# elu + 1 in a linear-attention layer: a second ScalarE pass and one VectorE operation in place of two

## The diff under test

VectorE's minimum (`d_min`) goes. After the Exp, a second ScalarE activation reads the bank, takes the larger of the value and 0, and writes it back to the same bank. VectorE then does one operation: it adds 1 to the bank and takes the smaller of that and the Exp. It waits for the second activation (`a_relu`).

```diff
@@ phi, on VectorE
-                    e = esc[n % 4]
-                    dv.tensor_scalar(e[:, :], e[:, :], 1.0, None, ALU.min)._wait_ge(a_exp, n + 1).then_inc(d_min, 1)
-                    dv.scalar_tensor_tensor(dst, bank[:, :].rearrange("p (j t) -> p j t", t=CH), 0.0,
-                                            e[:, :].rearrange("p (j t) -> p j t", t=CH), ALU.max, ALU.add
-                                            )._wait_ge(d_min, n + 1).then_inc(d_phi, 1)
+
+                    dv.scalar_tensor_tensor(dst, bank[:, :].rearrange("p (j t) -> p j t", t=CH), 1.0,
+                                            esc[n % 4][:, :].rearrange("p (j t) -> p j t", t=CH), ALU.add, ALU.min
+                                            )._wait_ge(a_relu, n + 1).then_inc(d_phi, 1)
@@ exps, on ScalarE
                     ac.activation(esc[n % 4][:, :], bank[:, :], AF.Exp)._wait_ge(p_qk, n + 1).then_inc(a_exp, 1)
+                    ac.activation(bank[:, :], bank[:, :], AF.Relu)._wait_ge(a_exp, n + 1).then_inc(a_relu, 1)
```

More of the change, by code:

```diff
@@ L139, in build @@
         d_set, d_bn, d_agg, d_nmr = sem("d_set"), sem("d_bn"), sem("d_agg"), sem("d_nmr")
-        d_min, d_phi, d_mask = sem("d_min"), sem("d_phi"), sem("d_mask")
+        d_phi, d_mask = sem("d_phi"), sem("d_mask")
         d_den, d_rec, d_att, d_k, d_fin = sem("d_den"), sem("d_rec"), sem("d_att"), sem("d_k"), sem("d_fin")
         a_ln, a_rstd, a_xn, a_exp = sem("a_ln"), sem("a_rstd"), sem("a_xn"), sem("a_exp")
+        a_relu = sem("a_relu")
         a_v, a_sh, a_warm = sem("a_v"), sem("a_sh"), sem("a_warm")
```

## The program it belongs to

```python
xn = layernorm(x)
q, k, v = xn @ Wq.T, xn @ Wk.T, xn @ Wv.T          # 16 heads of 64
phi_q, phi_k = elu(q) + 1, elu(k) + 1              # elu(a) + 1 = max(a, 0) + min(exp(a), 1)
# causal linear attention, by head, over the tokens t:
S += outer(phi_k[t], v[t]);  z += phi_k[t]
out[t] = (phi_q[t] @ S) / (phi_q[t] . z + 1e-5)
y = x + out @ Wo.T + bo + ffn(xn)                  # ffn: a complex-valued linear map
```

## Where the time went without the edit

| what | value |
|---|---|
| three runs, us | 1507.16, 1312.53, 1529.42 |
| profiled execution, us: its own time, and its span (slowest core) | 1314.99, 1313.5 |
| TensorE matmuls busy | 1209.7 us, 92% of the span |
| VectorE busy | 817.0 us, 62% |
| ScalarE busy | 409.2 us, 31% |
| GpSimd busy | 311.9 us, 24% |
| line 515, minimum (256 times) | 103.5 us, mean 404 ns |
| line 516, sum (256 times) | mean 692 ns |
| line 599, Exp (256 times) | 152.1 us, mean 596 ns |
| loads of activation tables in the whole run | 1, 1.3 us (1283 ns) |

### Profiler output for the unedited kernel

One profiled execution on the slowest core, in us unless ns is written; L12 is line 12 of the kernel. 1 busy time (PEld: TensorE's weight loads), 2 busy tenths in 40 slices (PEclk: granted clock), 3 DMA queues, 4 the chain that ended last, 5 costly groups with the idle time before them and its releaser, 6 DMA issues.

```text
span 1313.5 us, 23153 instructions; the slowest of 8 cores (1304.3 to 1313.5 us)
## 1 busy us (share of the span) xinstructions
PE 1209.7 (92%) x8416; PEld 569.9 (43%) x8416; DVE 817.0 (62%) x1543; ACT 409.2 (31%) x706; POOL 311.9 (24%) x217
## 2 busy tenths in 40 slices
PE   0068899999999999999999999999999999999998
PEld 0023444444444444444444444444444444444444
DVE  3046666666676666766666666667666667755654
ACT  1033423333333333233333333332333233322221
POOL 9972111211121122112211211221122112211231
PEclk9989999999999999999999999999999999999999
DMA  9955464455545444744555465446535653433243
GB/s 194 179 144 102 97 129 115 121 142 129 110 124 145 120 118 125 132 120 117 140 129 111 123 145 129 115 119 143 127 104 134 130 114 107 110 104 83 72 137 113
DMA packets 234047, 162.58 MB, mean 124 GB/s; under 512 B 206288, under 2 KB 206416, under 8 KB 233424
## 3 DMA queue, kind: packets, MB, share of 16 engines
q1 hardware_dynamic: 231120, 152.70, 47.8%
q0 software_dynamic: 2816, 8.39, 3.9%
HBM read 85.56 MB, written 33.55 MB: 91 GB/s over the span
## 4 chain that ended last, share of the span: by engine, by line
PE 83%; DVE 5%; DMA 5%; ACT 3%; issue 3%; SPq 0%; ACTq 0%; DVEq 0%
PE G L319 30%; PE G L327 18%; PE G L341 15%; PE G L337 7%; PE K L351 4%; DMA xfm<-xn 4%; PE C L360 3%; DVE esc L515 2%; PE C L375 2%; PE C L370 2%; PE S L386 2%; ACT esc L599 1%; DVE phk L516 1%; ACT xn L632 1%; ACT sbf L617 1%
## 5 line engine op out<-in xcount | busy, mean ns | idle before, releaser
L515 DVE TENSOR_SCALAR esc<-esc 128x512 bf16<-128x512 bf16 x256 | 103.5, 404 | 388.5 <-ACT esc L599 388.5
L319 PE MATMUL G<-xfm,wk_sb 128*128 128x512 bf16 x1024 | 245.4, 384 | 81.5 <-DMA xfm<-xn 71.8
L599 ACT ACTIVATE esc<-G 128x512 bf16<-128x512 f32 x256 | 152.1, 596 | 379.3 <-PE G L319 378.0
L319 PE MATMUL G<-xfm,wq_sb 128*128 128x512 bf16 x1024 | 243.2, 381 | 10.9 <-DVE phk L516 7.7
L237 POOL TENSOR_TENSOR xd<-xfm 128x512 bf16<-128x512 bf16 x64 | 73.8, 1153 | 755.0 <-PE K L351 754.7
L327 PE MATMUL G<-wv_sb,xfm 128*128 128x512 bf16 x1024 | 244.4, 382 | 2.2 <-DVE res L550 2.2
L341 PE MATMUL G<-wo_sb,afm 128*128 128x512 bf16 x1024 | 241.9, 379 | 0.0
L241 POOL TENSOR_TENSOR res<-res,bias 128x1024 f32<-128x1024 f32 x64 | 150.6, 2352 | 211.5 <-DMA res<-x 211.5
L319 PEld LDWEIGHTS G<-xfm,wk_sb 128*128 128x128 bf16 x1024 | 97.3, 99 | 203.6 <-issue 96.6
L525 DVE TENSOR_TENSOR sc<-C,mask 128x1024 bf16<-128x1024 f32 x128 | 155.5, 1215 | 5.1 <-PE C L360 5.1
L319 PEld LDWEIGHTS G<-xfm,wq_sb 128*128 128x128 bf16 x1024 | 96.9, 98 | 130.3 <-issue 20.5
(11 more groups left out here) (41 smaller groups left out, 801.1 us busy)
## 6 DMA issues: line engine op xcount, KB each, us to landing
xln<-x SPq DMA_DIRECT2D x64, 512.0 KB, 5.1
res<-x SPq DMA_DIRECT2D x64, 512.0 KB, 3.5
y<-res SPq DMA_DIRECT2D x64, 512.0 KB, 5.5
wk_sb<-wk POOLq DMA_DIRECT2D x8, 256.0 KB, 16.7
wq_sb<-wq POOLq DMA_DIRECT2D x4, 512.0 KB, 19.1
wv_sb<-wv POOLq DMA_DIRECT2D x2, 1024.0 KB, 23.6
wo_sb<-wo POOLq DMA_DIRECT2D x2, 1024.0 KB, 23.3
xfm<-xn SPq DMA_TRANSPOSE x64, 3.2
```

The costliest lines, as they stand in the source:

```text
L319: mm = pe.matmul(bank[:, :], w[:, i, kc, :], xfm[m % 3][:, kc, :], start=(kc == 0), stop=(kc == 7))
L515: dv.tensor_scalar(e[:, :], e[:, :], 1.0, None, ALU.min)._wait_ge(a_exp, n + 1).then_inc(d_min, 1)
L599: ac.activation(esc[n % 4][:, :], bank[:, :], AF.Exp)._wait_ge(p_qk, n + 1).then_inc(a_exp, 1)
```

## A guess before measuring

TensorE, busy for 92% of the span, was taken to bound the kernel. From 1312.5 us, the lowest of three times, less 20.2 us of waits plus 10.6 us for the second pass, it predicted 1303 us, range 1289 to 1319 us.

## Measured

Change in run time: -0.84%.

The changed kernel took 1303.22 us (four runs, 1301.33 to 1304.50); the ratio to the kernel before is 0.9916, 95% interval 0.9896 to 0.9936, so it is 0.6 to 1.0% faster.

What follows compares the result with a forecast made beforehand.

Steps and rivals of the forecast that it cites:

- a gain of 20.2 us: TensorE's waits for phi, 13.9 + 6.3 us in 23 waits, all put down to long minima and taken as the possible gain.
- a price of 10.6 us: Second ScalarE pass on phi's path in the fourth group: some 59 slots each wait 0.18 us.
- Cause of the gain: VectorE's minimum, median 294 ns, takes up to 2184 ns; one ended beside a GpSimd addition, its projection starting 1.11 us late.
- The later phi itself: Fourth group: a second ScalarE pass at 0.60 us puts about 0.26 us more on the path than a normal minimum.
- the 0.37 us from phi's end to the projection's start: Read at one waiting case, phi at 715.62 us to projection at 715.99 us, and used for the fourth group.
- 0.08 us: Fourth group's slack before the change: projection could start at 695.90 us, just ahead of its actual start at 695.98 us.
- The 0.34 us taken for a normal minimum: VectorE's minimum in the fourth group's chain, against which the second pass's 0.60 us was set.
- ScalarE's added 150 us are off the path: Apart from the slot wait, ScalarE's added 150 us cost nothing, since neither ScalarE nor VectorE is full.
- the strongest way to a slower kernel: Each Relu waits for a 1.28 us table load: about 66 us more, 1379 us; slower by over 2% had chance 0.05.
- The chances: Whole kernel's time: faster by over 2% 0.05, within 2% 0.90, slower by over 2% 0.05.

## Looking back

### Why the sum came out and two of its terms were wrong

The kernel became 0.84% faster (ratio 0.9916, 0.9896 to 0.9936) because the change takes away VectorE's minimum on SBUF, which GpSimd's addition of the bias held up. In the steady slots (slots 1 to 57 of the pipeline, 18.73 us each when nothing is late) 36 of the 57 minima of the fourth group took 0.34 to 1.82 us in place of 0.29 us, and the next projection stood still behind the longer ones. The number that shows it: with the old kernel's two operations kept and only that addition left out, the time was 1300.7 us, ratio 0.9903; with the changed kernel and the old minimum put back on a tile that nothing reads, it was 1316.1 us, ratio 1.0021.

1303 us were predicted and 1303.2 us measured, but that the sum came so close is luck. The forecast added up a gain of 20.2 us and a price of 10.6 us. In the steady slots they measured 13.5 and 2.7 us: both terms were too large, with opposite signs, and the errors nearly cancelled. The 2.9 us that the rest of the span became shorter were not forecast.

- Cause of the gain (the long minima that end with GpSimd's addition): right, and shown by the two runs above. The saved 110 us of VectorE's busy time is not the gain in the steady part: with max(x, 0) on VectorE its busy time rose to 878.5 us and the steady slots still lost only 5.7 us, against 12.3 us before.
- Its size (all 20.2 us of TensorE's waits for phi, "I put them all down to such long minima"): this step failed. With the addition left out of the old kernel, the steady slots (1 to 57) took 13.5 us less, and that is what the addition cost there on the profiled, slowest core (8.8 to 13.1 us on the other seven). Of the waits 9.8 us lay after 180 us, and they went. The other 10.4 us lay in the fill (from the first projection to the first state matmul); without the addition the old kernel still has 10.4 us there, and the changed kernel 7.5 us, because in the fill of the changed kernel the chain of waits goes through the Exp, the second pass, VectorE's one operation and the statistics and normalisation of later chunks, one behind the other. Nine minima of the old kernel's fill were long as well (0.39 to 2.18 us, the longest of all among them), but eight of them ended 0.15 us after other work of GpSimd (products and sums of its start-up, a difference) and just one after an addition of a chunk's bias. The fill became 4.1 us shorter; how much of that these minima make was not separated.
- Its price (a slot's fourth phi comes later and "each of some 59 slots waits 0.18 us: 10.6 us"): this step failed. Measured, it is 2.7 us: with the addition left out of both kernels, the steady slots take that much more with the second pass than with the minimum. The later phi itself is about as reckoned (0.26 us): it ends 4.98 us after the start of the slot's state matmuls in place of 4.70 us. What was wrong is the 0.37 us from phi's end to the projection's start, which was read at one projection and used for all. It holds for the first projection of a block of four chunks, one slot in four (0.36 to 0.45 us in 13 slots of the changed kernel). Any other projection that waited started 0.14 to 0.15 us behind phi. An ordinary projection that nothing delays starts 5.19 us after the state, so such a slot had 5.19 - 4.70 - 0.15 = 0.34 us to spare, not 0.08 us. It takes 0.28 us more and stays at 18.73 us; the first slot of a block is longer, 18.89 to 18.97 us, about 0.16 us x 13 = 2 us in all, and the rest lies in a few slots at the start of a sequence. The code has two more semaphore waits ahead of a block's first projection; that they make the difference is argued and wasn't tried. (The 0.34 us taken for a normal minimum was itself slightly held up; an undisturbed one takes 0.29 us.)
- That ScalarE's added 150 us are off the path: right as regards the steady part, since beside the first slots of a block just one, at the start of a sequence, is over 18.73 us (18.96 us), and the one table load stayed one (the strongest way to a slower kernel, a load for each pass, didn't happen).
- The chances: a gain of under 1% was called "within 2%", as it was; a gain this small is clear of noise all the same, with an interval that ends at 0.9936.

The traces also agree with a rule of the Trainium skill (SBUF — State Buffer, Who interferes with whom): VectorE in a two-port mode and GpSimd exclude each other for a whole instruction, and `tensor_scalar` is among the operations that can enter such a mode. Here the minimum, a `tensor_scalar` on SBUF, ended 0.14 to 0.16 us after the addition in all 36 cases, and the same kind of operation on PSUM was never held up (672 to 700 ns in 256). Which mode the minimum ran in, no run here shows.

### What to carry to other kernels

Read the spread of an operation's durations, not its mean alone: 294 ns at the median and 2184 ns at the most, with ends that fall just behind another engine's, was a collision here, and its price is paid where the next engine waits. It went from either side, by moving the short operation to PSUM or to ScalarE or by removing the long one on GpSimd, and the busy engine's total says nothing about it. A latency read from one wait should be read from several before it is multiplied by the number of slots.

### What the runs showed that was not expected

A 128x512 pass of ScalarE from PSUM back to PSUM took 582 ns, shorter than VectorE's of the same shape (700 ns at the median), and the choice between them was worth 1311.4 - 1303.2 = 8 us here. And the undisturbed minimum is no worse than the second ScalarE pass: without the addition of the bias the old form took 1300.7 us and the new one 1302.9 to 1304.3 us. Of that difference 2.7 us lie in the steady slots, where the old form's phi comes 0.28 us earlier.

The changed kernel is not free of the collision. A small VectorE operation with all its operands on SBUF (128x1, 0.15 us at the median) took 1.55 to 1.56 us in the four cases that began while an addition of the bias ran, and ended 0.02 us after it:

```profile
1113.26 2.35 POOL L242 TENSOR_TENSOR res<-res,bias 128x1024 f32<-128x1024 f32 x1
1114.07 1.56 DVE L496 SCALAR_TENSOR_TENSOR nmr<-mv,rstd 128x1 f32<-128x1 f32 x1
```

It costs nothing that shows in the time: the changed kernel without that addition took 1302.9 to 1304.3 us, against 1301.3 to 1304.5 us with it.
